# A bias row copied to 128 instead of 127 partitions, and the second half's one-hot matrices built in pieces

## The edit

The row copy (L1647) and its destination get 128 partitions instead of 127; the subtraction (L1215) still takes 127 of them. For the second half of stage B, the routing steps from GRP to HOT start one step earlier, the two instructions of `tile_hots` go to two steps instead of one, each one-hot matrix of `row_hots` is made in two pieces of half the size in two steps, and the copy of the slot list moves from step 31 to step 33. The first half's routing keeps its steps.

```diff
         SGM, GRP, MSK, PRE, TOP, POS, WTS, HOT, EID, INV, SLT = (
-            (23, 20), (24, 22), (25, 23), (25, 24), (28, 23), (26, 25), (30, 27), (31, 28), (34, 31), (33, 30), (35, 31))
+            (23, 20), (24, 21), (25, 22), (25, 23), (28, 22), (26, 24), (30, 26), (31, 27), (34, 31), (33, 31), (35, 33))
...
-        def last_row(k):
-            return rt[0:P - 1, raw_slot(k) * BT:(raw_slot(k) + 1) * BT]
+        def row_copies(k):
+            return rt[:, raw_slot(k) * BT:(raw_slot(k) + 1) * BT]
...
-            def tile_hots(n, buf):
+            def tile_equal(n, buf):
                 hot = buf[:, 0:2 * TH * n].rearrange("p (k n) -> p k n", k=2 * TH)
                 link(v.tensor_tensor(hot, spread(io16[:], [0, 2 * TH], [1, n]), spread(lohi16[:, 2 * TH:], [1, 2 * TH], [0, n]),
                                      ALU.is_equal))
+
+            def tile_named(n, buf):
                 hot4 = buf[:, 0:2 * TH * n].rearrange("p (k t n) -> p k t n", k=2, t=TH)
                 v.tensor_tensor(hot4, hot4, spread(id16[:], [0, 2], [1, TH], [0, n]), ALU.mult).then_inc(hots, 1)
+
+            def tile_hots(n, buf):
+                tile_equal(n, buf)
+                tile_named(n, buf)
+
+            def row_part(c, part, buf):
+                rows = slice(part * TH // 2 * P, (part + 1) * TH // 2 * P)
+                return v.tensor_tensor(buf[:, rows].rearrange("p (k r) -> p k r", r=P), spread(io16[:], [0, TH // 2], [1, P]),
+                                       spread(lohi16[:, c * TH + part * TH // 2:], [1, TH // 2], [0, P]), ALU.is_equal)
...
                 if T == HOT[h]:
-                    tile_hots(GB * NT, rt[:].bitcast(F16))
+                    tile_equal(GB * NT, rt[:].bitcast(F16))
+                if T == HOT[h] + h:
+                    tile_named(GB * NT, rt[:].bitcast(F16))
                 for c in range(2):
-                    if T == HOT[h] + 1 + c:
-                        row_hots(c, yg[:, c].rearrange("p k v -> p (k v)").bitcast(F16))
+                    buf = yg[:, c].rearrange("p k v -> p (k v)").bitcast(F16)
+                    if h == 0 and T == HOT[h] + 1 + c:
+                        row_hots(c, buf)
+                    if h == 1 and T == HOT[h] + 2 + 2 * c:
+                        row_part(c, 0, buf)
+                    if h == 1 and T == HOT[h] + 3 + 2 * c:
+                        row_part(c, 1, buf).then_inc(hots, 1)
...
-                        v.tensor_tensor(rows, rows, last_row(k), ALU.subtract).then_inc(b_folded, 1)
+                        v.tensor_tensor(rows, rows, row_copies(k)[0:P - 1], ALU.subtract).then_inc(b_folded, 1)
...
-                        a.dma_start(last_row(k), bass.AP(row.tensor, row.offset, [[0, P - 1], [1, BT]])).then_inc(in_raw[raw_slot(k)], 16)
+                        a.dma_start(row_copies(k), bass.AP(row.tensor, row.offset, [[0, P], [1, BT]])).then_inc(in_raw[raw_slot(k)], 16)
```

## The computation

```python
x = x + _L0_xattn_ref(_layernorm(x), ctx_1024, ...)   # stage A, 8 experts, top 2
x = x + _L0_ffn_ref(_layernorm(x), ...)               # stage B, 16 experts in 4 groups
x = x + _L1_xattn_ref(_layernorm(x), ctx_1024, ...)   # stage C
x = x + _L1_ffn_ref(_layernorm(x), ...)               # stage D

def _L0_ffn_ref(x, Wg, W1, b1, W2, b2, W3, b3):
    ...
    weights, indices = _gate(x2, Wg)
    for e in range(E):
        we = jnp.sum(weights * (indices == e), axis=-1)
        h = jax.nn.silu(x2 @ W1[e].T + b1[e]) * (x2 @ W3[e].T + b3[e])
        y = y + (h @ W2[e].T + b2[e]) * we[:, None]
```

## Baseline

| | before |
|---|---|
| median of 3 runs | 886.69 us |
| profiled execution, own time | 887.16 us |
| span of that profile | 884.2 us |
| PE busy | 763.7 us (86%) |
| DVE busy | 633.5 us (72%) |
| ACT busy | 502.1 us (57%) |
| POOL busy | 398.2 us (45%) |
| mean granted TensorE clock | 0.942 |
| L1650 (ACTq) in the chain that ended last | 3% |

### Profiler output for the unedited kernel

The page is one execution under the profiler, slowest core; times in us unless marked ns, Lnnn a source line. Parts: engine busy times, 40 slices in busy tenths (PEclk is TensorE's granted clock), DMA queues, the critical chain, the costliest instruction groups (busy, mean ns, idle before and its releaser), DMA issues.

```text
span 884.2 us, 17572 instructions
## 1 busy us (share of the span) xinstructions
PE 763.7 (86%) x5374; PEld 584.3 (66%) x5374; DVE 633.5 (72%) x1875; ACT 502.1 (57%) x990; POOL 398.2 (45%) x462
## 2 busy tenths in 40 slices
PE   7489787786998889798879999978999998997897
PEld 5478676675887678687668888844555554554675
DVE  6878533453856958666976788677888887885786
ACT  2755433453775466577546677724565555555796
POOL 5447773006710077751037774046766444455100
PEclk9689977987999999989999999989999999999899
DMA  9294556465411222911213432034455446441011
GB/s 325 89 336 147 187 175 205 166 194 172 125 59 48 79 71 65 359 52 27 68 48 90 124 85 56 24 106 120 134 144 145 119 117 177 110 125 49 13 37 48
DMA packets 96368, 106.54 MB, mean 120 GB/s; under 512 B 12604, under 2 KB 70348, under 8 KB 94999
## 3 DMA queue, kind: packets, MB, share of 16 engines
q1 hardware_dynamic: 76856, 78.04, 28.2%
q0 software_dynamic: 8608, 18.22, 8.1%
q10 hardware_dynamic: 10816, 9.16, 3.4%
HBM read 69.19 MB, written 36.18 MB: 119 GB/s over the span
## 4 chain that ended last, share of the span: by engine, by line
PE 52%; DVE 19%; POOL 9%; issue 8%; ACT 4%; ACTq 3%; DMA 3%; SPq 2%; DVEq 0%; POOLq 0%
PE y_ps L1937 4%; PE y_ps L2067 3%; ACTq L1650 3%; PE y_ps L2166 3%; PE hid_ps L2052 3%; POOL yg L657 2%; POOL xr L648 2%; PE hid_ps L2142 2%; PE hid_ps L2154 2%; PE hid_ps L1925 2%; PE hid_ps L2143 2%; PE tr_ps L2222 2%; DVE hl L1147 2%; PE hid_ps L2036 2%; PE y_ps L1939 1%
## 5 line engine op out<-in xcount | busy, mean ns | idle before, releaser
L648 POOL DMA_INDIRECT xr<-b_tokens,idx_sb x70 | 67.5, 964 | 121.8 <-DVE idx_sb L909 100.6
L1147 DVE TENSOR_TENSOR hl<-hid_ps,hh 128x512 fp32r<-128x512 f32 x78 | 53.7, 689 | 87.0 <-ACT hh L1577 86.5
L657 POOL DMA_INDIRECT yg<-a_rows,idx_a x64 | 61.2, 957 | 79.5 <-DMA a_rows<-yo 56.2
L1937 PE MATMUL y_ps<-region,hh 128*128 x312 | 88.3, 360 | 8.9 <-DVE hl L1147 8.4
L1334 DVE TENSOR_REDUCE negmax<-hid_ps 128x4 f32<-128x512 f32 x128 | 85.8, 683 | 7.3 <-PE hid_ps L2143 6.9
L679 POOL DMA_INDIRECT yg<-b_rows,idx_b x64 | 62.3, 973 | 37.9 <-issue 35.5
L1571 ACT ACTIVATE zb<-hid_ps 128x512 f32<-128x512 f32 x78 | 46.5, 596 | 53.9 <-PE hid_ps L1917 42.9
L2143 PE MATMUL hid_ps<-region 128*128 128x512 f32 x128 | 75.9, 594 | 0.0
L2067 PE MATMUL y_ps<-region,hh 128*128 x280 | 74.8, 344 | 0.1
L1937 PEld LDWEIGHTS y_ps<-region,hh 128*128 128x128 f32 x312 | 62.5, 200 | 16.8 <-issue 16.3
L1925 PE MATMUL hid_ps<-ident,zb 128*128 128x128 f32 x312 | 51.7, 292 | 25.1 <-ACT zb L1571 25.1
(11 more groups left out here) (359 smaller groups left out, 2302.6 us busy)
## 6 DMA issues: line engine op xcount, KB each, us to landing
region<-k_strips SPq DMA_DIRECT2D x128, 64.0 KB
region<-k_strips SPq DMA_DIRECT2D x32, 256.0 KB, 3.0
region<-hl SPq DMA_DIRECT2D x128, 64.0 KB
k_strips<-k_halves SPq DMA_DIRECT2D x24, 256.0 KB, 4.3
region<-nought SPq DMA_DIRECT2D x6, 1024.0 KB
a_rows<-yo SPq DMA_DIRECT2D x20, 256.0 KB
b_rows<-yo SPq DMA_DIRECT2D x18, 256.0 KB
staged<-a_w_in SPq DMA_DIRECT2D x16, 256.0 KB, 5.7
```

The lines of the kernel that those rows point to most:

```text
L648: g.indirect_dma_start(xr[:, q % 3, j * RB:j * RB + w], None, src, bass.IndirectOffsetOnAxis(ap=rows.bitcast(U32), axis=0)).then_inc(x_til ...
L657: g.indirect_dma_start(yg[:, b % 2, k, j * P:(j + 1) * P], None, ys[h], bass.IndirectOffsetOnAxis(ap=idx[:, h, k, t:t + 1].bitcast(U32), a ...
L1147: v.tensor_tensor(hl[:, n % 2, :], hid_ps[2 + n % 2][:], hh[:, n % 2, :].bitcast(F32), ALU.subtract).then_inc(a_hl, 1)
L1937: t.matmul(y[:, c0:c0 + 2 * P], hh[:, n % 2, cs], w2a[:, bass.ds(e * (2 * FA) + c * 2 * P, 2 * P)], start=c == 0, stop=False)
```

## Measured

Change in run time: -3.6%.

The kernel after takes 857.15 us (median of 4 runs, 855.55 to 859.16). Against the kernel before, run beside it, the ratio is 0.9642 with a 95% interval of 0.9598 to 0.9686: 3.6% faster, about 32 us. The profiled execution took 856.62 us, its span is 853.5 us.

What follows compares the result with a forecast made beforehand. ScalarE's sequencer, blocked at weight loads behind the 127-row copy, was taken to limit the first expert layer. 886.7 - 34 (wider copy) + 2 (late slot list, net) = 855 us, expected between 843 and 868.

Steps and rivals of the forecast that it cites:

- ScalarE's sequencer, held at its weight loads: First expert layer: weight-load issue after each bias-row copy can hold ScalarE 6 to 10 us; six block for 41.5 us.
- The 127 rows trickle through one DMA engine: Bias-row copy, first expert layer: 127 partitions go to one engine and fill the queue, 128 go to 16.
- The other side: Bias-row copy: blocking comes from repeatedly reading one row, not row count; only late slots count, about 889 us; slower 0.02.
- 34 us from the first part: First expert layer: seven intervals at 10.8 us instead of 112.7 us measured give 37 us, counted as 34 us.
- The clock that sagged behind each stall: First expert layer: the clock, 0.77 against 0.92 behind each stall, comes back when the weight loads stop blocking.
- 2 us lost by the second part: Second part: smaller VectorE pieces save perhaps 1.5 us, the later slot list loses about 3 us; net loss 2 us.
- the gather that stands open behind the late slot list: Slot list copied two steps later, right before its gather: its 3.8 us latency stands open, a loss of about 3 us.

## Looking back

### Why the prediction was right, and where its terms were off

The prediction was 855 us, between 843 and 868; the time is 857.15 us. The main cause of the outcome: behind a DMA of 127 rows ScalarE's next DMA issue was held for up to 10.0 us, and behind one of 128 rows it is not. Widening the copy alone, with the second part left out, took 848.09 us, a ratio of 0.9575 (0.9536 to 0.9615) to the kernel before.

*ScalarE's sequencer, held at its weight loads, limits the first expert layer.* Right. Six weight loads blocked for 41.5 us in all before; with 128 rows each takes 0.33 to 0.35 us to issue, and in the kernel after the copy lands in 3.3 to 5.2 us.

*The 127 rows trickle through one DMA engine.* Right, as far as shares and packets of the DMA queue can show it. A copy of 113 rows, also a prime number, still blocked loads for up to 8.77 us and took 879.07 us in its one run (883.0 us for the kernel before beside it); one of 122 rows, 2 x 61, blocked once, for 3.43 us, and took 856.30 us. So it is neither the number of rows nor being short of a multiple of 16, but what divides the count. In the 5 us from the start of a copy its DMA queue takes at most 6.2% of the time of 16 engines with 127 rows and 6.1% with 113, no more than one engine has (6.25%); with 122 rows it takes up to 11.4%, under two engines' 12.5%; with 128 rows it takes at least 14.0%. And against 127 or 113 rows each copy of 122 rows brings one more packet under 512 B, each of 128 rows fifteen more (12604, 12612 and 12724 in all), as if every engine used added one: one, two and sixteen engines. The Trainium skill, DMA: Bandwidth & Descriptors, section "Why a DMA increments its semaphore by 16 and not by 1", puts it as the largest number of engines up to 16 that divides the row count: 1 for 127 and 113, 2 for 122, 16 for 128. The runs agree with it in these shares and packets and in how much the loads block (six, five, one and none of eight); no row of a trace here shows which engine moved which row.

*The other side: repeated reading of one row blocks the queue, about 889 us.* Fell. The copy of 128 rows reads the same row 128 times.

*34 us from the first part.* A little low: the copy alone gave 4.25% of about 886 us, 38 us (34 to 41). That it came so near is in part luck. The working counted the seven intervals between the eight row copies, 37 us, cut to 34 us; in the kernel after they take 83.7 us instead of 112.7 us, a gain of 29 us. The load behind the last copy, blocked for 10.0 us, stood outside the count; without that block some 11 us more were gained (the lead over the kernel before grows from 29.9 to 40.8 us there). The clock that sagged behind each stall came back as forecast: from 80 to 142 us it is 1.00 instead of 0.89. Not foreseen was that the gain is partly handed back in the same layer. Up to its step 54 the kernel after is 40.8 us ahead; at step 55 it loses 3.2 us, because GpSimd, which had waited 4.6 us for VectorE there, now comes last: its 24 gathers hold back a small rstd computation, VectorE waits 3.14 us for that, and TensorE 2.46 us behind it.

*2 us lost by the second part.* The step that failed is the size of this term. Alone the second part is 1.2% slower (ratio 1.0119, 1.0084 to 1.0154), about 10 us; on top of the wider copy, 0.9642 against 0.9575 is some 6 us, with intervals that overlap. The prediction saw one wait, the gather that stands open behind the late slot list: 3.3 us, as forecast. It missed the other: the last quarter of the one-hot matrices is made in the step that multiplies it, and TensorE stands 4.1 us. Behind the two waits TensorE's granted clock falls to near its lower level, 1.2 GHz: it is 0.51 from 425.8 to 430.0 us, where the next up-projection matmul takes 0.79 us instead of 0.47 us. The three steps around these waits lose 10.5 us, where about 3 us was forecast. Moving pieces and slot list up by one step took the first wait away, halved the second and cut the loss of these steps to 4.6 us. The shorter pieces themselves bring little: just ahead of the waits the kernel after has gained 5.4 us over stage B, the wider copy alone, with whole matrices, 2.6 us. From the start to the end of stage B the second part costs 7.7 us on top of the wider copy and 7.8 us alone, by the profiled executions.

The total came out close by luck: the first term was about 4 us too small and the second about 4 us too kind. One thing stays open: the first layer is the same in the kernel after and in the one with the wider copy alone, but in the two profiled executions it is 35.3 and 39.6 us faster than before. The kernel after falls back at its steps 38 to 40, where it waits for rows scattered by GpSimd and the other does not, yet at step 54 the two are level again (40.8 and 41.1 us); they part behind it, in several small steps. Whether that is chance of one execution was not tried.

### What to carry to other kernels

Before issuing a DMA look at what divides its number of rows: 128 was moved at once, 122 mostly in time, 127 and 113 one engine's worth at a time. When an issue takes microseconds in an engine's sequencer, look at the transfer issued before it, not at the one that blocks. One more row, which nothing reads, gave 38 us here. When work is cut into pieces that end later, list who consumes the last piece and in which step: a shorter instruction helps nothing if its consumer then waits.

### What the runs showed of the hardware

A DMA of 127 rows of 2 KB issues in 0.25 to 0.48 us; it is the next issue on the same engine that blocks, until 10.1 to 15.7 us after it in the two kernels that have it. Not every time: the first load behind such a copy, 5.5 us later, went in 0.36 us, and another, 8.7 us later, in 0.33 us. The latter stood behind the fastest of the eight copies (61 packets in its first 5 us, the others 25 to 59); why the first found room, no run shows. The copies of 127 rows took at most 6.2% of the time of 16 DMA engines, one engine's worth, with 25 to 61 packets in 5 us; those of 128 rows took at least 14.0% and, in the kernel after, landed 3.3 to 5.2 us after the issue. Those of 122 rows took up to 11.4%, under two engines' worth, and the loads behind them mostly passed, yet the kernel was still 8 us slower than with 128, of which about 4 us came with the one load that blocked for 3.43 us.
